# First layer of a hybrid network: the state update's inputs made by VectorE, and the squares of y added by one VectorE pass

## What was changed

VectorE makes `xw` itself: right behind each half of `xdt` it multiplies the same half of the PSUM bank by the weight of the state update, in two products per chunk. That weight is dt times the decay to the chunk's end, made once per block by a small product (wd). The bank of xa or xb is free only behind the second product. The tree of three additions on GpSimd goes; one VectorE reduction (Osm), placed between the es products a1 and the fill F1, adds the eight tiles of squares into a tile `sqs` of its own. GpSimd keeps the decay of the state and small operations.

```diff
--- before.py
+++ after.py
@@ -286,6 +286,7 @@
         st = sb("st", [P, NZ, HD])
         yb = sb("yb", [P, NZ, P])
         sq = sb("sq", [P, NZ, P])
+        sqs = sb("sqs", [P, P])
         rr = sb("rr", [P, 4])
         xres = sb("xres", [P, 2, C])
         NR = 6
@@ -306,12 +307,12 @@
                     (1, "F2"): "b0 b1 b2 b3", (1, "F4"): "dt x0", (1, "F5"): "x1",
                     (2, "F0"): "h0", (2, "F1"): "x2 h1 p1", (2, "F2"): "x3 h2", (2, "F3"): "cs x4 h3", (2, "F4"): "x5 h4", (2, "F5"): "we x6",
                     (3, "F0"): "h5", (3, "F1"): "x7 h6", (3, "F2"): "x8 h7", (3, "F4"): "xe"}
-        DVE_ORDER = "Oyg xa xb gb ce a0 F0 a1 F1 a2 F2 Orv a3 Ores F3 sa F4".split()
+        DVE_ORDER = "Oyg xa xb gb ce a0 F0 a1 Osm F1 a2 F2 Orv a3 Ores F3 sa F4".split()
         DVE_FILL = {(0, "F0"): "gn", (0, "F1"): "z0 z1", (0, "F2"): "z2 n0 n1", (0, "F3"): "z3 n2 n3 z4", (0, "F4"): "z5 z6 z7",
                     (1, "F1"): "b0 b1 b2 b3", (1, "F4"): "x0 dT",
                     (2, "F0"): "x1", (2, "F1"): "p1 x2", (2, "F2"): "x3", (2, "F3"): "cs x4", (2, "F4"): "x5",
-                    (3, "F0"): "x6", (3, "F1"): "x7", (3, "F2"): "t3 x8", (3, "F3"): "xe"}
-        POOL_ORDER = "s0 xw Ot dec F1 Or F2".split()
+                    (3, "F0"): "x6", (3, "F1"): "x7", (3, "F2"): "t3 x8", (3, "F3"): "xe", (3, "F4"): "wd"}
+        POOL_ORDER = "s0 dec F1 Or F2".split()
         POOL_FILL = {(0, "F1"): "n0 n1", (0, "F2"): "n2 n3"}
         SP_ORDER = "e0 F1 F2 a2 F3 a3 Ores F4 F5".split()
         SP_FILL = {k: v for k, v in PE_FILL.items()} | {(3, "F4"): "r0", (3, "F5"): "r1"}
@@ -363,10 +364,10 @@
         dve_names = {"gn": ["gn"], "dT": ["dtu"], "xe": ["sB", "sC", "sD"]} | {f"n{c}": [f"st{c}", f"mv{c}"] for c in range(CH)}
         dve_names |= {f"b{k}": [f"l{k}"] for k in range(KC)} | {f"x{d}": conv(d) for d in range(ND)}
         dveA = Count(sem("dve_a"), sum((dve_names.get(u, []) for u in flat(DVE_ORDER, DVE_FILL)), []))
-        dveP = Count(sem("dve_p"), "mx d2 rc s q p15 p13 p11 p9 p7 p5 p3 p1 dt da csb w hi r1 mid r2 lo csT csN".split())
+        dveP = Count(sem("dve_p"), "mx d2 rc s q p15 p13 p11 p9 p7 p5 p3 p1 dt da csb w hi r1 mid r2 lo csT csN wd".split())
         dveZ = Count(sem("dve_z"), [f"zs{d}" for d in range(NZ)])
-        dveB = Count(sem("dve_b"), per_chunk("xa", "xb", "gm", "bt", "ce", "m0", "m1", "m2", "m3"))
-        dveO = Count(sem("dve_o"), per_chunk("sa", "yg", "rv", "o1", "o2"))
+        dveB = Count(sem("dve_b"), per_chunk("xa", "wa", "xb", "wb", "gm", "bt", "ce", "m0", "m1", "m2", "m3"))
+        dveO = Count(sem("dve_o"), per_chunk("sa", "yg", "sm", "rv", "o1", "o2"))
         act_names = {"dt": ["dts"], "xe": [f"th{ND-1}"]} | {f"n{c}": [f"tn{c}"] for c in range(CH)} | {f"b{k}": [f"xf{k}", f"hi{k}"] for k in range(KC)}
         act_names |= {f"x{d}": [f"raw{d}", f"cv{d}"] for d in range(ND)} | {f"h{d}": [f"th{d}"] for d in range(ND - 1)}
         actA = Count(sem("act_a"), sum((act_names.get(u, []) for u in flat(ACT_ORDER, ACT_FILL)), []))
@@ -376,8 +377,8 @@
         actO = Count(sem("act_o"), per_chunk("sq"))
         poolA = Count(sem("pool_a"), sum(([f"ve{c}", f"r{c}", f"nu{c}", f"nm{c}"] for c in range(CH)), []))
         poolP = Count(sem("pool_p"), ["s0"])
-        poolB = Count(sem("pool_b"), per_chunk("xw", "dec"))
-        poolO = Count(sem("pool_o"), per_chunk("t4", "t2", "t1", "r"))
+        poolB = Count(sem("pool_b"), per_chunk("dec"))
+        poolO = Count(sem("pool_o"), per_chunk("r"))
         xc_in, csd_out = sem("xc_in"), sem("csd_out")
         wt_in = [sem(f"wt_in{i}") for i in range(RW)]
         rhs_in = [sem(f"rhs_in{i}") for i in range(2)]
@@ -525,26 +526,12 @@
                         dveO.wait(pool, t, f"sa_{CH-1}", 1)
                         settle(pool, spare[1])
                         poolP.inc(nc.gpsimd.memset(st[:, :, :], 0.0), "s0")
-                    if s == "xw":
-                        actP.wait(pool, t, "wend")
-                        dveB.wait(pool, t, f"xb_{c}")
-                        prev(peB, pool, t, "st", c)
-                        w = smb[:, p, WEND, c * NH:(c + 1) * NH].unsqueeze(2).to_broadcast([P, NH, HD])
-                        poolB.inc(nc.gpsimd.tensor_tensor(xw[:, :].rearrange("p (h d) -> p h d", h=NH), xdt[:, :].rearrange("p (h d) -> p h d", h=NH), w, ALU.mult), f"xw_{c}")
                     if s == "dec":
                         actB.wait(pool, t, f"bd1_{c}")
                         e = etot[:, p, c, :].unsqueeze(2).to_broadcast([P, NZ, HD])
                         poolB.inc(nc.gpsimd.tensor_tensor(st[:, :, :], st[:, :, :], e, ALU.mult), f"dec_{c}")
 
                 def stage_o(t, p, s, c, mode):
-                    if s == "Ot":
-                        actO.wait(pool, t, f"sq_{c}")
-                        settle(pool, spare[1])
-                        poolO.inc(nc.gpsimd.tensor_tensor(sq[:, 0:4], sq[:, 0:4], sq[:, 4:8], ALU.add), f"t4_{c}")
-                        poolO.wait(pool, t, f"t4_{c}")
-                        poolO.inc(nc.gpsimd.tensor_tensor(sq[:, 0:2], sq[:, 0:2], sq[:, 2:4], ALU.add), f"t2_{c}")
-                        poolO.wait(pool, t, f"t2_{c}")
-                        poolO.inc(nc.gpsimd.tensor_tensor(sq[:, 0], sq[:, 0], sq[:, 1], ALU.add), f"t1_{c}")
                     if s == "Or":
                         dveO.wait(pool, t, f"rv_{c}")
                         prev(dveO, pool, t, "o1", c)
@@ -569,7 +556,7 @@
                     elif kind == "O":
                         dveO.wait(pe, t, f"{'rv' if name[0] == 's' else 'o2'}_{c}", wrapped + (1 if c == str(CH - 1) else 0))
                     elif kind == "B":
-                        count, event = {"e0": (actB, "E0"), "e1": (actB, "E1"), "xa": (dveB, "xa"), "xb": (dveB, "xb"), "gb": (dveB, "bt"),
+                        count, event = {"e0": (actB, "E0"), "e1": (actB, "E1"), "xa": (dveB, "wa"), "xb": (dveB, "wb"), "gb": (dveB, "bt"),
                                         "st": (dveO, "sa")}.get(name[:2]) or (actB, f"n{name[1]}")
                         count.wait(pe, t, f"{event}_{c}", wrapped)
                     elif name[0] == "n":
@@ -685,7 +672,7 @@
                         ydiag(t, c, int(s[1]))
                         return
                     if s == "st":
-                        poolB.wait(pe, t, f"xw_{c}")
+                        dveB.wait(pe, t, f"wb_{c}")
                         pairs = xw[:, :].rearrange("p (q u d) -> p u q d", q=NZ, u=2)
                         for u in range(2):
                             mm = nc.tensor.matmul(out[u * NS:(u + 1) * NS, :], bt[:, :], pairs[:, u], start=True, stop=True)
@@ -696,9 +683,9 @@
                     out = bank(*u)
                     at = t + 1 if c == CH - 1 else t
                     if s == "Oss":
-                        poolO.wait(pe, t, f"t1_{c}")
+                        dveO.wait(pe, t, f"sm_{c}")
                         free(u, at, mode)
-                        mm = nc.tensor.matmul(out[:, 0:2], sq[:, 0], ones[:, 0:2], start=True, stop=True)
+                        mm = nc.tensor.matmul(out[:, 0:2], sqs[:, :], ones[:, 0:2], start=True, stop=True)
                     if s == "Oout":
                         dveO.wait(pe, t, f"yg_{c}")
                         free(u, at, mode)
@@ -817,7 +804,7 @@
                     y = yb[:, :, :].rearrange("p d i -> p (d i)")
                     if s == "Osq":
                         dveO.wait(act, t, f"yg_{c}")
-                        prev(peO, act, t, "ss", c)
+                        prev(dveO, act, t, "sm", c)
                         actO.inc(nc.scalar.activation(sq[:, :, :].rearrange("p d i -> p (d i)"), y, ACT.Square), f"sq_{c}")
 
                 walk(act, ACT_ORDER, ACT_FILL, stage_a, stage_z, stage_b, stage_o)
@@ -915,6 +902,9 @@
                         peB.wait(v, t, f"a3_{CH-1}", 2)
                         dveP.inc(nc.vector.tensor_copy(csT[:, p], b16[0:48, 0:CH * P]), "csT")
                         dveP.inc(nc.vector.tensor_scalar(csN[0:48, p], b16[0:48, 0:CH * P], -1.0, None, ALU.mult), "csN")
+                    elif n == "wd":
+                        actP.wait(v, t, "wend")
+                        dveP.inc(nc.vector.tensor_tensor(smb[:, p, WEND, :], smb[:, p, WEND, :], smb[:, p, DTV, :], ALU.mult), "wd")
                     elif n == "xe":
                         silu_a(t, p, ND - 1)
                     else:
@@ -945,12 +935,14 @@
                         peB.wait(v, t, f"{s}_{c}")
                         if j == 0:
                             prev(peB, v, t, "d3", c)
-                            prev(poolB, v, t, "xw", c)
+                            prev(peB, v, t, "st", c)
                             if c == 0:
-                                dveP.wait(v, t, "csN")
+                                dveP.wait(v, t, "wd")
                         half_h = lambda x: x.rearrange("p (h d) -> p h d", d=HD)
```

(6 more changed lines are left out.)

## The computation

```python
zxbcdt = einsum('blc,dc->bld', xn, in_proj_w)     # z 1024, xBC 1152, dt 16 columns
xBC = silu(conv(xBC) + conv1d_b)                  # causal, 4 taps
xh, Bm, Cm = ...                                  # 16 heads x 64, 64 states, 64 states
dt = softplus(dt + dt_bias); A = -exp(A_log)
def step(h, inp):                                 # h: 16 heads x 64 x 64 states
    h = h * exp(dt*A)[..., None, None] + einsum('bh,bhp,bs->bhps', dt, x, B)
    y = einsum('bhps,bs->bhp', h, C)
y = (ys + D * xh) * silu(z)
y = y * rsqrt(mean(y*y, -1) + EPS) * rms_w
x = x + relu(batchnorm(conv2d(y @ out_proj_w.T)))
```

## Where the time went without the edit

| | before |
|---|---|
| time, median of 3 | 4608.3 us (4603.83 to 4615.76) |
| the profiled execution: time, span | 4603.82 us, 4601.6 us |
| busy in the span: TensorE, VectorE, ScalarE, GpSimd | 4014.9, 2828.3, 1688.9, 948.1 us |

### Profiler output for the unedited kernel

How to read it: one execution, slowest core, us unless ns; L and a number is a source line. 1 busy time by engine, 2 the same in 40 slices (tenths; PEclk the granted TensorE clock), 3 DMA queues, 4 the chain that set the end, 5 groups by cost and what they waited for, 6 DMA issues and landing times. The chain is left out here.

```text
span 4601.6 us, 55285 instructions
## 1 busy us (share of the span) xinstructions
PE 4014.9 (87%) x19160; PEld 2832.7 (62%) x19160; DVE 2828.3 (61%) x5096; ACT 1688.9 (37%) x2714; POOL 948.1 (21%) x1049
## 2 busy tenths in 40 slices
PE   2699999999999999999967999999911999999998
PEld 1566666666666666666635666666611777777776
DVE  5576667776667776667635666666665544555553
ACT  1344444444444444444432222222200444444442
POOL 3122222222223222222220000000111122212221
PEclk9799999999999999999988999999955999999999
DMA  8222222222222222222220111111112455555553
GB/s 313 104 94 85 88 95 99 84 97 92 91 94 97 88 96 90 93 98 93 85 86 17 56 57 57 56 57 59 64 49 61 135 142 145 158 159 149 142 144 83
DMA packets 162510, 454.55 MB, mean 99 GB/s; under 512 B 21784, under 2 KB 24168, under 8 KB 161856
## 3 DMA queue, kind: packets, MB, share of 16 engines
q1 hardware_dynamic: 143824, 402.47, 25.0%
q0 software_dynamic: 18416, 48.55, 4.9%
HBM read 372.00 MB, written 79.44 MB: 98 GB/s over the span
## 5 line engine op out<-in xcount | busy, mean ns | idle before, releaser
L596 PE MATMUL ring<-xnh,wt 128*128 128x512 f32 x1152 | 487.2, 423 | 12.7 <-ACT xnh L743 6.5
L597 PE MATMUL ring<-xnl,wt 128*128 128x512 f32 x1152 | 460.8, 400 | 0.0
L598 PE MATMUL ring<-xnh,wt 128*128 128x512 f32 x1152 | 460.5, 400 | 0.0
L706 PE MATMUL ring<-wcf,yb 128*128 128x512 f32 x1024 | 457.7, 600 | 0.0
L970 DVE TENSOR_TENSOR es<-es,gm 128x512 f32<-128x512 f32 x256 | 253.4, 995 | 313.2 <-ACT es L803 313.2
L932 DVE SCALAR_TENSOR_TENSOR cv<-raw,cw,cv 128x512 f32<-128x512 f32 x432 | 354.7, 821 | 92.4 <-ACT cv L779 76.9
L1848 ACT CAST wdh<-wdr 128x1024 fp32r<-128x1024 f32 x176 | 184.2, 1048 | 473.4 <-PE psD L1833 288.9
L1918 DVE TENSOR_TENSOR wdl<-wdr,wdh 128x1024 fp32r<-128x1024 f32 x176 | 215.2, 1224 | 177.8 <-ACT wdh L1848 177.8
L706 PEld LDWEIGHTS ring<-wcf,yb 128*128 128x128 f32 x1024 | 190.7, 191 | 215.8 <-issue 215.8
L1946 DVE TENSOR_TENSOR al<-av,ah 128x512 fp32r<-128x512 f32 (+1 forms) x176 | 121.9, 693 | 325.2 <-ACT ah L1865 325.2
L596 PEld LDWEIGHTS ring<-xnh,wt 128*128 128x128 f32 x1152 | 222.9, 194 | 117.5 <-issue 43.5
(11 more groups left out here) (308 smaller groups left out, 8167.1 us busy)
## 6 DMA issues: line engine op xcount, KB each, us to landing
wt<-win_split SPq DMA_DIRECT2D x288, 512.0 KB, 3.2
wdr<-in_w_down SPq DMA_DIRECT2D x176, 512.0 KB, 3.8
wur<-in_w_up SPq DMA_DIRECT2D x32, 682.5 KB, 5.4
rows<-xrow SPq DMA_DIRECT2D x64, 272.0 KB, 2.1
gx<-in_x_ch SPq DMA_DIRECT2D x8, 2048.0 KB, 14.2
xc<-in_x_ch SPq DMA_DIRECT2D x16, 1024.0 KB, 5.0
xres<-in_x_tok SPq DMA_DIRECT2D x64, 256.0 KB, 3.6
tokens<-xres SPq DMA_DIRECT2D x64, 256.0 KB, 2.1
```

Of the source, the lines that this page charges most:

```text
L596: nc.tensor.matmul(out[:, :], wt[:, s, 0, q], xnh[:, i, :], start=(i == 0), stop=False)
L597: nc.tensor.matmul(out[:, :], wt[:, s, 0, q], xnl[:, i, :], start=False, stop=False)
L598: mm = nc.tensor.matmul(out[:, :], wt[:, s, 1, q], xnh[:, i, :], start=False, stop=(i == KC - 1))
L706: mm = nc.tensor.matmul(out[:, :], yb[:, d, :], wcf[:, d, :], start=(d == 0), stop=(d == NZ - 1))
```

## On the chip

New time over old: 0.9939, so faster.

| | before | after |
|---|---|---|
| time, median of 4 | 4607.69 us (4603.83 to 4615.76) | 4580.32 us (4578.58 to 4583.91) |
| the profiled execution: time, span | 4603.82, 4601.6 us | 4580.61, 4578.8 us |
| busy: TensorE, VectorE, ScalarE, GpSimd | 4014.9, 2828.3, 1688.9, 948.1 us | 4005.2, 2830.5, 1696.6, 590.4 us |

The changed kernel is faster: ratio 0.9939, 95% interval 0.9922 to 0.9957. GpSimd lost 358 us of work; VectorE's busy time did not move (2.2 us more).

A forecast was written before the change was run, and what follows sets the result against it. The prediction held TensorE busy nearly all of the first layer, so only its waits for VectorE could shrink. With VectorE's added and returned work nearly cancelling before ce, it expected 10 to 40 us off: 4584 us, range 4535 to 4625.

The forecast's parts named there:

- GpSimd's company lengthens VectorE's products: First layer, each chunk: running beside GpSimd costs ce about 1.5 us, four es products 0.30 each, conv steps 0.13 each.
- on the path to ce it nearly cancels: VectorE up to ce: 1.4 us of new products stand ahead of ce, which becomes 1 to 1.5 us shorter.
- The danger named: Decay product falls on ce, which keeps 2.3 us or more and comes 0.8 us later in all 64 chunks.
- the size of the pass: VectorE's one pass over 1,024 squares per chunk: 1.2 to 1.4 us, from two half-size products at 0.69.
- strongest other way: ce comes 0.8 us later in all 64 chunks and the strided pass costs 2 us: about 4650 us; slower given 0.23.
- VectorE's load falls by 0.4 us per chunk: VectorE, each chunk: 2.5 to 2.8 us added, 3.6 given back less some 0.6; load falls by perhaps 0.4.
- The added work: VectorE, each chunk: two new products, together 1.3 to 1.4 us, and the pass, 1.2 to 1.4; sum 2.5 to 2.8.
- What GpSimd's two operations had cost: VectorE, each chunk: 3.6 us given back, less some 0.6 that the remaining decay product still takes.
- the conv steps: VectorE's conv steps, about 7 per chunk, each lose 0.13 us to GpSimd's company.
- 10 to 40 us off TensorE's waits: First layer: TensorE's waits for VectorE, chiefly for ce and the state sum, shrink by 10 to 40 us.
- The wait for the state sum: TensorE's 26.6 us wait for the sum that frees a bank; the state sum was to end a little earlier.

## Afterwards

### Why the prediction was right

The prediction, 4584 us in a range of 4535 to 4625, met the measured 4580.3 us. Its mechanism held: GpSimd's operations had lengthened VectorE's products, and taking them away shortened TensorE's waits. Several of its sizes did not hold, and part of the gain came by a way it did not name, so that the central value lies this close is partly luck.

**The main cause.** GpSimd's product for the state update started right ahead of ce on VectorE and held up ce and the es products behind it. With that product alone moved to VectorE the kernel took 4574.4 us against 4609.6 (ratio 0.9927, 0.9908 to 0.9945), the whole gain, and TensorE's listed waits between 300 and 2300 us fell from 120.5 to 89.7 us, 26.8 of these 30.8 us at ce and es. With the sum of squares alone moved it took 4629.2 us (ratio 1.0055, 1.0034 to 1.0075). Both together measured 4580.3 us. So the first half of the change earns; the second half costs time by itself, and on top of the first it changes nothing that can be measured (0.9939, 0.9922 to 0.9957, for both).

**Right: GpSimd's company lengthens VectorE's products.** The prediction read this off ce, 2.87 us beside GpSimd where two es products of half its size would make 1.4. With GpSimd's two operations cut to slivers and VectorE's instructions untouched, ce took 1.22 us, es 0.71 in place of 0.99, VectorE's busy time fell by 211 us and the kernel to 4500.0 us. The Trainium skill has the rule on its page "SBUF — State Buffer", section "SBUF: two separate sides": the port pair that VectorE and GpSimd share is an exclusive lock, held for a whole instruction by whichever starts first; a VectorE operation with two inputs in SBUF takes part against a GpSimd operation that reads SBUF. The traces agree: GpSimd's product of 1.90 us starts 0.1 us ahead of ce, ce takes 2.87 us every time (2865 to 2881 ns), and it ends 1.08 us behind that product's end in every chunk, where its own length is 1.21.

**Right: on the path to ce it nearly cancels.** 1.36 us of new products went ahead of ce and ce lost 1.51 us in the mean. From the start of xdt to the end of ce the second chunk of a block took 4.39 us before and 3.93 after (ce began 1.20 us later and was 1.66 shorter), and TensorE's wait fell from 2.26 to 1.80 us. The danger named, that the decay product would now fall on ce and keep it at 2.3 us in all chunks, came in small: in 15 of 64 chunks the decay product starts 0.3 us ahead and ce takes 1.80 us. In the others ce starts first and takes 1.21 us; in a block's second chunk the decay product (1.77 in place of 1.05 us) and the es products wait behind it, in the mean the decay product hardly changed (1.31 and 1.38 us).

**Wrong: the size of the pass.** The prediction took 1.2 to 1.4 us for the pass over the squares, from products of contiguous rows (2 us stood only in its strongest other way); it took 1.92 us and brought TensorE a new wait, 26.6 us between 300 and 2300 us. With the pass reading neighbours in memory, in place of elements 512 bytes apart, it took 1.21 us, the wait fell to 3.9 us and the kernel to 4553.3 us. So the stride was the missing 0.7 us, and by the ratios to the kernel before (0.9939 with the strided pass, 0.9884 with neighbours) it cost some 25 us of time, waiting and low clock together. Another place for the pass in VectorE's list was not tried. The same page of the Trainium skill, section "Specifications (TRN2)", says that full bandwidth needs at least two hits in a line of 16 bytes, which elements 512 bytes apart don't have; the two durations agree with it.

**Wrong: VectorE's load falls by 0.4 us per chunk.** It did not move: 2828.3 us before, 2830.5 after. The added work was told as 2.5 to 2.8 us per chunk and is 3.28 by its durations, because of the pass: 128 products of 0.68 us and 64 passes of 1.92, together 210 us. What GpSimd's two operations had cost was told nearly right in sum, 3.0 us per chunk against 3.3 (the 211 us over 64 chunks). One term of that sum was too large: the conv steps were taken to lose 0.13 us each, and with GpSimd's operations cut to slivers they lost 0.04 (0.825 to 0.784 us). The time fell all the same because what was taken away stood on the path to ce, and part of what was added stands where TensorE does not wait for it.

**Met in time, by another split: "10 to 40 us off TensorE's waits".** Listed waits between 300 and 2300 us went from 120.5 to 113.9 us, over 58 and 58.75 chunks; for 64 chunks that makes 9 us less, just under the range. The wait for the state sum, told to end a little earlier, stayed (26.6 and 26.5 us). The part of the layer between the first and the last state matmul shrank by 20.9 us. The rest fits the clock: in before, TensorE's granted clock fell to 1.2 GHz for 78.5 us of it, after for 57.9. In the kernel before, the stretch from a block's first state matmul to its second took 30.68 us at full clock and 32.31 with 3.4 us at the low one, so an estimate for the 20.6 us is 10 us. In half of the blocks before, one stretch followed the wait of 2.26 us for ce; none did at 1.80 us. That those came from the wait is shown: with TensorE kept busy through it by idle matmuls they were gone in all blocks. But the stretches then appeared at the block's end and the time stayed at 4606.0 us (ratio 0.9993, 0.9984 to 1.0002). So what the clock gives back cannot be read from one wait alone, and the split of 9 and 10 us comes from one trace of each kernel; it is not settled closer than that.

**Why one half gives everything** had not been foreseen, in the prediction or before the runs. The new products read PSUM on one side, and beside GpSimd's tree they take 0.68 us as ever. In the kernel with these products alone on VectorE the tree's first step runs largely during them, so that ce met only its end, in many chunks none of it (mean 1.50 us), and es was 0.81 us, hardly more than the 0.80 that it is without the tree. There was little left for the second half to earn at VectorE, and it costs 1.92 us there. That both kernels take the same time all the same is a balance. With the pass added, TensorE's listed waits rose from 89.7 to 113.9 us, and its time at 1.2 GHz between the first and the last state matmul fell from about 99 to 57.9 us, worth some 20 us if each 3.4 us at the low clock costs 1.63 us (32.31 less 30.68, an estimate from one trace of each kernel). The mean granted clock points the same way in every run: 0.940 to 0.943 in the four with the product alone moved, 0.946 to 0.947 in the four of the changed kernel. Why the low clock became rarer with the pass is not shown. Nor was it tried to leave the product on GpSimd and start it behind ce.

### What to carry to other kernels

Before moving work from GpSimd to VectorE to save GpSimd's company, find the one operation that starts just ahead of a VectorE product with two SBUF operands on the critical path: here moving that one gave the whole gain in time, and moving a second one brought no more. VectorE's products with one input in PSUM kept their 0.68 us beside GpSimd here, so such work can stand where GpSimd runs. Price a strided pass from a strided row or test it with neighbours, and when TensorE waits, look at the granted clock behind the wait as well as at the wait.

### What the runs showed of the hardware that was not expected

- A VectorE reduction of 128x1024 to 128x128 elements took 1.93 us (median) with its elements 512 bytes apart and 1.21 us with neighbours.
- VectorE products of PSUM and SBUF took 0.68 to 0.69 us beside GpSimd's operations (39 of the 128 new ones ran beside them for over 0.3 us), where a product of two SBUF operands was held up (ce 1.65 in place of 1.21 us behind the first addition).
- The low clock moves: matmuls that filled 1.9 us of a wait of 2.26 took away the low stretches behind it, and the total at 1.2 GHz rose from 78.5 to 109.1 us in other places, with no change in time that could be measured.
